# Two adaLN blocks with top-2 expert FFNs: the experts' constants added to the turned sum, and the gates turned later

## The chip, the cores and the metric

The kernel runs on one core of a Trainium2 chip, in fp32. The metric is device time in microseconds of one execution, over several runs: the median of three was 1825.71 us for the kernel before, from 1824.18 to 1827.39.

## The reference, cut to what matters

Two layers are run over x of 4 x 1024 x 256. Each has an attention stand-in (a Mamba-2 block in layer 0, a DeltaNet block in layer 1) and a mixture-of-experts FFN, both behind a layer norm with modulation and in front of a gated residual. The FFN, per token:

```
h      = x @ down_w + down_b                           # 256 -> 128
logits = x @ router_w + router_b - 1e-7 * cost
topv, topi = top_k(softmax(logits), 2);  gate = softmax(topv)
for k in 0, 1:                                         # the two chosen experts
    for e in 0..7:                                     # HID = 128,256,384,512,128,256,384,512
        hm  = h * onehot(topi[k])[e]                   # zero where e was not chosen
        acc = acc + (gelu(gelu(hm) @ w1[e] + b1[e]) @ w2[e] + b2[e])
    out = out + acc * gate[k]
out = out + 0.1 * (gelu(gelu(h) @ shared_w1 + shared_b1) @ shared_w2 + shared_b2)
out = out @ up_w + up_b + (gelu(x) @ core_w + core_b)
```

An expert that was not chosen still adds the constant gelu(b1) @ w2 + b2. So each token's sum has, beside the weighted expert outputs, a part that is linear in its gates: a vector of nine gate values (eight experts and a constant 1) times a 9 x 128 matrix, which the kernel calls `cw` and works out once per layer.

## The kernel before, in words

The 1024 positions are cut into eight blocks of 128; a block holds 128 positions of all four batches, 512 tokens, and row r of a block is batch r. For each block there are four pieces of work: Mamba (`attn0`), FFN of layer 0, DeltaNet (`attn1`), FFN of layer 1. Each engine has its own program, an instance of the same walk (`walk`, `beside`). An FFN is cut into 56 slots by `FFN_ORDER`; a Mamba part has 23 steps and a DeltaNet part 32. The tables AHEAD0 and AHEAD1, written out by hand, say how many FFN slots are issued ahead of each attention step. The main loop makes six turns. A turn has a Mamba half (step list of `attn0`, block i+1) and a DeltaNet half (`attn1`, block i). In each half the last slots of one FFN (TAIL, from slot 17) run first and then the first 17 slots of the other layer's FFN (HEAD). FIRST_AHEAD0 and SETUP_AHEAD1 serve the halves before the loop, LAST_AHEAD1 the one behind it; the last FFN of all runs alone. All engines follow the same order, and wait for each other by semaphores.

In an FFN, the hidden products (L1665) take one 128 x 128 weight tile and 512 tokens each, 21 tiles in all, written in turn to PSUM banks F0 and F1; ScalarE applies gelu (L890) into a ring of eight buffers, `u_ring`. The output products (L1689) take 128 tokens as the stationary operand and w2 as the moving one, and gather one unit (an expert, or the shared one) in bank F2 or F3. VectorE multiplies a unit by its gate and adds it to the sum `fo` (L1318, L1320; the shared one without a gate, L1313). The units come in the order 0, 1, shared, 3, 2, 4, 7, 5, 6. Tiles 4 to 7 of the hidden layer belong to expert 3, tiles 8 to 10 to expert 2.

The slot `gates` transposes the gates (128 tokens x 9 per row) into F0 (L1671), ScalarE copies them to `gatesT` (L901), 9 x 512. In the shared unit each of the four rows has one product of the shared expert (L1689) and then one of `gatesT` with `cw` (L1692), a contraction over nine partitions, in the same sum. The shared unit waits for `gatesT`. At the end `turn` transposes `fo` to F2 by four TensorE transposes (L1714), ScalarE copies that to `foT` (L906), and `up` multiplies it by up_w (L1721) into banks that hold the core products (L1708) already. Other lines that the prediction names: L1494 is a Mamba row's sum of squares on TensorE, behind ScalarE's squares (L818) and POOL's two additions (L679, L682); L1507 and L1513 are its products with the state; L1421 transposes of a norm; L1428 and L1604 a DeltaNet part's projections and attention products.

Of the kernel before, what the change touches and what calls it, by code (L numbers as in the profile page):

```python
# [22 lines left out]
P = 128  # L23
B = 4
# [30 lines left out]
SHARED = -1  # L55
UNITS = [0, 1, SHARED, 3, 2, 4, 7, 5, 6]

FFN_ORDER = ["down", (0, 1), (2, 3), 0, (4, 5), 1, (6, 7), "gates", SHARED, (8, 9), 3, (10, 11),  # L60
             2, "norm_sums", (12, 13), 4, (14, 15), "norm_root", (16, 17), 7, "norm_rows",
# [69 lines left out]
def program(nc, dram, out):  # L131
    ctx = ExitStack()
    with ctx:
# [1223 lines left out]
        def _(pe):  # L1357
# [274 lines left out]
            def ffn(y, blk, following, part=ALL):  # L1632
# [3 lines left out]
                for slot in FFN_SLOTS[part.start:part.stop]:  # L1636
# [13 lines left out]
                    elif slot[0] == "hidden":  # L1650
                        for j in slot[1:]:
# [10 lines left out]
                            if j >= 2:  # L1662
                                pe.wait_ge(*u_made[y](blk, j - 2))
                            c0 = hidden_w(j)
                            pe.matmul(F[j % 2][:, :], w[:, c0:c0 + P], gl[:, :], start=True, stop=True  # L1665
                                      ).then_inc(hid_raw[y].sem, 1)
                    elif slot == "gates":
                        pe.wait_ge(*gates_made[y](blk))
                        pe.wait_ge(*u_made[y](blk, 6))
                        for r in range(B):  # L1670
                            last = pe.transpose(F[0][0:GC, r * P:(r + 1) * P], gates[:, r, :], ident[:, :])  # L1671
                        last.then_inc(gates_turned[y].sem, 1)
                    elif slot[0] == "out":
                        n, r = slot[1:]
                        shared = UNITS[n] == SHARED
                        js = range(UNIT_FIRST[n], UNIT_FIRST[n] + UNIT_TILES[n])
                        if r == 0:
                            if n == 0:

                                pe.wait_ge(*rt_max[y](blk))  # L1680
                            if n >= 2:
                                pe.wait_ge(*fo_made[y](blk, n - 2))
                            if shared:
                                pe.wait_ge(*gatesT_made[y](blk))
                            pe.wait_ge(*u_made[y](blk, js[-1]))
                        t = slice(r * P, (r + 1) * P)
                        for j in js:
                            c0 = out_w(j)
                            last = pe.matmul(F[2 + n % 2][:, t], u[j % RING][:, t], w[:, c0:c0 + L],  # L1689
                                             start=(j == js[0]), stop=(j == js[-1] and not shared))  # L1690
                        if shared:
                            last = pe.matmul(F[2 + n % 2][:, t], gatesT[:, t], cw[y][:, :], start=False, stop=True)  # L1692
                        if r == B - 1:
# [17 lines left out]
                    elif slot == "turn":  # L1711
                        pe.wait_ge(*fo_made[y](blk, NE))
                        for r in range(B):
                            last = pe.transpose(F[2][:, r * P:(r + 1) * P], fo[:, r * P:(r + 1) * P], ident[:, :])  # L1714
                        last.then_inc(fo_turned[y].sem, 1)
# [33 lines left out]
def hidden_w(j):  # L1749
    t = expert_tile(j)  # L1750
    return W_S1 if t is None else W_E1 + t * P
# [8 lines left out]
def ffn_slots():  # L1760

    slots = []
    for step in FFN_ORDER:
# [4 lines left out]
        else:  # L1768
# [10 lines left out]

AHEAD0 = [5, 4, 5, 0, 0,  # L1780
          5, 1, 0, 6, 1, 6, 2,
          0, 0, 2, 3, 0, 1, 3,
          4, 5, 0, 3,
          ]
AHEAD1 = [1, 7, 9, 2, 0,
          4, 3, 3, 0, 2, 0, 0,
          3, 3, 1, 0, 2, 0, 1,
          0, 1, 1, 0, 0, 0, 3,
          0, 5, 5, 0, 0, 0]
FIRST_AHEAD0 = [2, 0, 7, 4, 4,  # L1790
                1, 2, 1, 2, 1, 2, 5,
                3, 1, 5, 1, 0, 5, 4,
                3, 1, 1, 1,
                ]
LAST_AHEAD1 = [1, 3, 5, 8, 2,
               4, 1, 0, 1, 7, 1, 1,
               0, 2, 1, 1, 1, 0, 1,
               2, 3, 4, 1, 2, 0, 0,
               0, 3, 1, 0, 0, 0]

# [7 lines left out]
SETUP_AHEAD1 = [0, 0, 1, 0, 0,  # L1808
                1, 1, 0, 0, 1, 0, 0,
                0, 0, 0, 1, 0, 0, 0,  # L1810
                0, 0, 0, 1, 0, 0, 0,
                1, 4, 1, 4, 2, 2]

# [86 lines left out]
```

## Time and profile before

| what | value |
|---|---|
| median of three runs | 1825.71 us |
| the profiled execution's own time | 1818.07 us |
| its span | 1816.3 us |
| TensorE, matrix products | 1577.5 us busy, 87% |
| TensorE, weight loads | 1115.3 us, 61% |
| VectorE | 1264.1 us, 70% |
| ScalarE | 735.3 us, 40% |
| GpSimd (POOL) | 250.8 us, 14% |
| mean granted TensorE clock | 0.945 of the full 2.4 GHz |

PE is TensorE's products and PEld its weight loads, which run beside them; DVE is VectorE, ACT ScalarE. Matrix products are pipelined, so a record's duration is longer than the distance to the next record; where several are merged into a row, the row starts with the first and ends with the last. The clock is given as a share of 2.4 GHz and is 1.00 or 0.50 at any moment. An fp32 product appears as two records, a transpose as one.

### The profile page before, as it was taken

What the parts mean: (1) busy time and instruction counts of PE and PEld (TensorE: products, weight loads), DVE (VectorE), ACT (ScalarE), POOL (GpSimd) and SP (SyncE); (2) the same over time, 40 slices, a digit from 0 to 9 for tenths busy, and PEclk for the clock granted to TensorE, in tenths of its full rate; (3) what the DMA queues carried; (4) which work ended last, traced back from release to release, by engine and by line L of the source; (5) the groups of instructions that cost most, each with busy time, mean ns of one, the idle gap of its engine ahead of it and who ended that gap; (6) DMA issues with size and microseconds to landing.
All of it is one profiled execution on the core that took longest, in us unless ns stands there. A gap on an engine that the chain in (4) does not pass through costs nothing.

```text
span 1816.3 us, 29437 instructions
## 1 busy us (share of the span) xinstructions
PE 1577.5 (87%) x10204; PEld 1115.3 (61%) x10204; DVE 1264.1 (70%) x3416; ACT 735.3 (40%) x1291; POOL 250.8 (14%) x358
## 2 busy tenths in 40 slices
PE   4776977799998899898998899998998989999968
PEld 3554654567666666556665666656665666665646
DVE  5795884588766986678765987758766887644642
ACT  0315422463444434453442634443443633434432
POOL 2150230013100230013200230003200131000000
PEclk8797987999999999999999999989998999999989
DMA  5131120012110211012110111001201111010010
GB/s 238 33 114 24 56 53 12 1 33 65 36 36 14 56 42 36 24 34 64 36 36 14 38 47 48 24 16 56 62 13 37 32 53 36 24 24 12 1 35 12
DMA packets 70271, 73.83 MB, mean 41 GB/s; under 512 B 4821, under 2 KB 63207, under 8 KB 69354
## 3 DMA queue, kind: packets, MB, share of 16 engines
q1 hardware_dynamic: 66666, 59.28, 10.2%
q0 software_dynamic: 3456, 12.58, 3.7%
q8 instruction: 92, 1.51, 0.3%
q14 instruction: 57, 0.47, 0.1%
HBM read 54.01 MB, written 5.26 MB: 33 GB/s over the span
## 4 chain that ended last, share of the span: by engine, by line
PE 63%; DVE 19%; issue 9%; ACT 6%; POOL 2%; DMA 0%; SPq 0%; DVEq 0%; POOLq 0%; ACTq 0%
PE F L1689 13%; PE F L1665 12%; PE A L1428 11%; PE F L1708 3%; PE A L1593 2%; DVE area_s L1110 2%; PE A L1584 2%; PE A L1604 2%; PE F L1692 2%; PE F L1428 2%; PE A L1496 2%; PE A L1513 1%; DVE area_s L1089 1%; PE F L1721 1%; PE A L1518 1%
## 5 line engine op out<-in xcount | busy, mean ns | idle before, releaser
L1689 PEld LDWEIGHTS F<-ffn_w,u_ring 128*128 128x128 f32 x2688 | 336.2, 194 | 94.0 <-issue 73.0
L1689 PE MATMUL F<-ffn_w,u_ring 128*128 128x128 f32 x2688 | 357.5, 280 | 21.3 <-issue 19.4
L1665 PE MATMUL F<-gl,ffn_w 128*128 128x512 f32 x672 | 335.7, 622 | 10.8 <-ACT u_ring L890 8.9
L890 ACT ACTIVATE u_ring<-F,ffn_c 128x512 f32<-128x512 f32 x336 | 225.1, 688 | 247.5 <-PE F L1665 245.7
L1665 PEld LDWEIGHTS F<-gl,ffn_w 128*128 128x128 f32 x672 | 118.5, 196 | 121.5 <-issue 86.2
L1320 DVE SCALAR_TENSOR_TENSOR fo<-F,gates,fo 128x128 f32<-128x128 f32 x448 | 125.8, 343 | 89.5 <-PE F L1689 86.1
L1428 PE MATMUL A<-hT,w_in 128*128 128x128 f32 (+1 forms) x704 | 159.6, 379 | 0.0
L709 POOL DMA_DIRECT2D x<-x x24 | 21.0, 874 | 838.5 <-DVE x L1054 656.7
L1428 PEld LDWEIGHTS A<-hT,w_in 128*128 128x128 f32 x704 | 103.7, 208 | 40.2 <-issue 40.0
L1428 PE MATMUL A<-lin_w,hT 128*128 128x512 f32 (+1 forms) x256 | 100.2, 521 | 20.3 <-DVE lst L1238 16.3
L1110 DVE TENSOR_TENSOR_SCAN area_s<-area_v,ident 128x256 f32<-128x256 f32 x96 | 94.4, 1042 | 0.0
L1428 PEld LDWEIGHTS A<-lin_w,hT 128*128 128x128 f32 x256 | 45.8, 196 | 56.0 <-issue 29.1
L861 ACT ACTIVATE tz<-A 128x512 f32<-128x512 f32 x32 | 19.1, 597 | 147.4 <-PE A L1604 147.4
L1199 DVE TENSOR_TENSOR xs<-A,rope 128x512 f32<-128x512 f32 x32 | 22.1, 692 | 72.5 <-PE A L1428 71.8
L751 ACT ACTIVATE hT<-A,mod_c 128x128 f32<-128x128 f32 x128 | 46.4, 468 | 61.7 <-PE A L1421 61.7
L1496 PE MATMUL A<-w_out,xs 128*128 128x256 f32 x256 | 63.1, 389 | 0.0
L751 ACT ACTIVATE hT<-F,mod_c 128x128 f32<-128x128 f32 x128 | 46.3, 470 | 41.2 <-PE F L1421 41.2
L1230 DVE TENSOR_TENSOR area_v<-A,upto 128x512 f32<-128x512 f32 x64 | 41.2, 685 | 30.7 <-PE A L1584 30.6
L1089 DVE SCALAR_TENSOR_TENSOR area_s<-area_v,mam_c,area_s 128x512 f32<-128x512 f32 x64 | 48.0, 751 | 18.0 <-ACT area_s L785 16.8
L1708 PE MATMUL F<-ffn_w,gh 128*128 128x256 f32 x256 | 58.6, 382 | 0.3 <-ACT hT L751 0.3
L1475 PE MATMUL A<-ident,xs 128*128 128x128 f32 x128 | 22.8, 307 | 38.0 <-DVE xs L1173 25.5
L818 ACT ACTIVATE ygq<-xs 128x512 f32<-128x512 f32 x32 | 20.2, 632 | 84.0 <-DVE xs L1153 84.0
(247 smaller groups left out, 2811.8 us busy)
## 6 DMA issues: line engine op xcount, KB each, us to landing
area_v<-decays SPq DMA_DIRECT2D x24, 512.0 KB, 3.7
x<-x POOLq DMA_DIRECT2D x24, 512.0 KB, 4.5
x<-gate_bias SPq DMA_DIRECT2D x21, 512.0 KB, 3.8
eb<-decays SPq DMA_DIRECT2D x64, 128.0 KB, 3.0
ffn_w<-in_ffn_w SPq DMA_DIRECT2D x2, 3232.0 KB, 16.3
x<-in_x SPq DMA_DIRECT2D x8, 512.0 KB, 5.1
ygq<-decays SPq DMA_DIRECT2D x8, 512.0 KB, 4.2
out<-x SPq DMA_DIRECT2D x8, 512.0 KB, 2.9
```

What stands on the lines that cost most here:

```text
L751: last = act.activation(hT[s][:, k, r * P:(r + 1) * P], bank[k][:, r * P:(r + 1) * P], ACT.Identity, scale=mod_c[g][:, 1, k, r:r + 1], bia ...
L890: act.activation(u[j % RING][:, :], F[j % 2][:, :], ACT.Gelu, bias=ffn_c[y][:, col:col + 1]).then_inc(u_made[y].sem, 1)
L1089: c.step(dve, blk, dve.scalar_tensor_tensor(o, src[:, :, k:k + P], w[k], o, ALU.mult, ALU.add))
L1110: last = dve.tensor_tensor_scan(seg[:, q:q + 2 * P], src[:, q:q + 2 * P], ident2[:, :], 0.0, ALU.mult, ALU.add)
L1230: dve.tensor_tensor(v3(am[k], 4), v3_(A[k][:, :], 4), bc(upto[:, :].unsqueeze(1), P, 4, P), ALU.mult).then_inc(am_made.sem, 1)
L1320: last = dve.scalar_tensor_tensor(fo[:, w], src[:, w], gates[:, r, e:e + 1], fo[:, w], ALU.mult, ALU.add)
L1428: last = pe.matmul(dst, lhs(k), rhs(k), start=(k == 0), stop=(k == KD - 1))
L1496: last = pe.matmul(bank[:, 0:D], yg_of[r][:, m, :], w_out[:, m, :], start=(m == 0), stop=(m == 3))
L1584: last = pe.matmul(A[q][:, n * D:(n + 1) * D], qkT[32 * q:32 * q + 32, 2 + n, :], qpar[32 * q:32 * q + 32, n, :, :], start=True, stop=True)
L1665: pe.matmul(F[j % 2][:, :], w[:, c0:c0 + P], gl[:, :], start=True, stop=True).then_inc(hid_raw[y].sem, 1)
L1689: last = pe.matmul(F[2 + n % 2][:, t], u[j % RING][:, t], w[:, c0:c0 + L], start=(j == js[0]), stop=(j == js[-1] and not shared))
L1708: pe.matmul(o, ghT[:, k, t], w[:, W_CORE + k * D:W_CORE + (k + 1) * D], start=(r % 2 == 0 and k == 0), stop=False, skip_group_check=True)
```

## The change

The nine-row products leave the shared unit. The constants are now added at the end, in `turn`: one product of 512 columns with `cw` as the stationary operand and `gatesT` as the moving one opens the sum in F2, and `fo` is added to it, turned, by four ordinary products with an identity matrix in place of four transposes. The slot `gates` moves from behind tiles 6 and 7 to behind tiles 8 and 9; its waits follow (tile 8's gelu in place of tile 6's; tile 10 waits for ScalarE's copy, since it writes to F0). The six tables of slots per step, of which one stays, are replaced.

```
-FFN_ORDER = ["down", (0, 1), (2, 3), 0, (4, 5), 1, (6, 7), "gates", SHARED, (8, 9), 3, (10, 11),
+FFN_ORDER = ["down", (0, 1), (2, 3), 0, (4, 5), 1, (6, 7), SHARED, (8, 9), "gates", 3, (10, 11),
...
                             if j >= 2:
                                 pe.wait_ge(*u_made[y](blk, j - 2))
+                            if j == 10:
+                                pe.wait_ge(*gatesT_made[y](blk))
...
                     elif slot == "gates":
                         pe.wait_ge(*gates_made[y](blk))
-                        pe.wait_ge(*u_made[y](blk, 6))
+                        pe.wait_ge(*u_made[y](blk, 8))
...
-                            if shared:
-                                pe.wait_ge(*gatesT_made[y](blk))
                             pe.wait_ge(*u_made[y](blk, js[-1]))
...
                             last = pe.matmul(F[2 + n % 2][:, t], u[j % RING][:, t], w[:, c0:c0 + L],
-                                             start=(j == js[0]), stop=(j == js[-1] and not shared))
-                        if shared:
-                            last = pe.matmul(F[2 + n % 2][:, t], gatesT[:, t], cw[y][:, :], start=False, stop=True)
+                                             start=(j == js[0]), stop=(j == js[-1]))
...
                     elif slot == "turn":
                         pe.wait_ge(*fo_made[y](blk, NE))
                         for r in range(B):
-                            last = pe.transpose(F[2][:, r * P:(r + 1) * P], fo[:, r * P:(r + 1) * P], ident[:, :])
+                            if r == 0:
+                                pe.matmul(F[2][:, :], cw[y][:, :], gatesT[:, :], start=True, stop=False, skip_group_check=True)
+                            last = pe.matmul(F[2][:, r * P:(r + 1) * P], fo[:, r * P:(r + 1) * P], ident[:, :], start=False,
+                                             stop=(r == B - 1), skip_group_check=True)
                         last.then_inc(fo_turned[y].sem, 1)
...
-AHEAD0 = [5, 4, 5, 0, 0,
-          5, 1, 0, 6, 1, 6, 2,
-          0, 0, 2, 3, 0, 1, 3,
-          4, 5, 0, 3,
+AHEAD0 = [6, 1, 7, 0, 2,
+          3, 0, 0, 6, 2, 6, 2,
+          0, 0, 3, 2, 0, 2, 4,
+          2, 5, 0, 3,
           ]
 AHEAD1 = [1, 7, 9, 2, 0,
-          4, 3, 3, 0, 2, 0, 0,
-          3, 3, 1, 0, 2, 0, 1,
-          0, 1, 1, 0, 0, 0, 3,
-          0, 5, 5, 0, 0, 0]
+          4, 3, 3, 0, 5, 0, 0,
+          0, 3, 1, 0, 2, 0, 1,
+          0, 1, 1, 0, 1, 0, 3,
+          0, 4, 5, 0, 0, 0]
...
 SETUP_AHEAD1 = [0, 0, 1, 0, 0,
-                1, 1, 0, 0, 1, 0, 0,
-                0, 0, 0, 1, 0, 0, 0,
-                0, 0, 0, 1, 0, 0, 0,
-                1, 4, 1, 4, 2, 2]
+                1, 1, 1, 1, 0, 0, 0,
+                0, 0, 0, 1, 0, 0, 1,
+                0, 3, 1, 0, 0, 0, 0,
+                0, 3, 1, 3, 1, 1]
```

FIRST_AHEAD0 and LAST_AHEAD1 are replaced likewise. In slots, the Mamba half's list read `... o6.3 core | turn up down | ...` around the steps of Mamba row 1 and reads `... o6.3 core turn | up down | ...` now (the bar is an attention step: the state products of row 1 at this place). At the half's end it read `gates | shared 0, 1, 2 | output row 3` with shared row 3 first in the next half, and reads `shared 0 | shared 1, 2, 3 | output row 3`, with tiles 8 and 9 and the gates first in the next half. In the last DeltaNet part `turn` and `up` stood on either side of a step and stand together now.

## Rows read from the trace of the kernel before

**Rows 1.** The page: busy time by engine, and the granted clock in 40 slices.
```profile
PE 1577.5 (87%) x10204; PEld 1115.3 (61%) x10204; DVE 1264.1 (70%) x3416; ACT 735.3 (40%) x1291; POOL 250.8 (14%) x358
...
PEclk8797987999999999999999999989998999999989
```

**Rows 2.** The page: the chain that ended last, shares of the span by engine.
```profile
PE 63%; DVE 19%; issue 9%; ACT 6%; POOL 2%; DMA 0%; SPq 0%; DVEq 0%; POOLq 0%; ACTq 0%
```

**Rows 3.** One line's instructions, L1657, once a turn: durations, first and last start.
```profile
L1657 PEldq FUSED_REGOPS  x6: 37/37/37, 434.4 to 1474.6; - x6
```

**Rows 4.** Windows, one turn of the loop: us, busy by engine, clock, DMA share, GB/s.
```profile
567.90:775.50 207.60, 188.10 (x1250) 132.72 (x1250) 153.28 (x417) 90.43 (x160) 28.78 (x39) 0.98 0.14 37
```

**Rows 5.** Timeline of TensorE, shared unit, Mamba half: start, duration, merged operations.
```profile
671.27 0.48 PE L1692 MATMUL F<-cw,gatesT 9*128 9x128 f32 x2
671.68 0.49 PE L1689 MATMUL F<-ffn_w,u_ring 128*128 128x128 f32 x2
672.10 0.48 PE L1692 MATMUL F<-cw,gatesT 9*128 9x128 f32 x2
...
673.35 0.38 PE L1494 MATMUL A<-ones,ygq 128*128 128x1 f32 x2
```

**Rows 6.** The chain in order of time, 640 to 790: start, duration, what.
```profile
678.11 3.57 PE F L1689 x32
...
684.26 0.87 PE A L1421 x8
...
702.77 1.72 PE F L1665 x4
```

**Rows 7.** Lines of TensorE: the nine-row products, count, busy us, mean ns.
```profile
L1692 PE MATMUL F<-cw,gatesT 9*128 9x128 f32 x128 | 34.2, 350 | 0.0
```

**Rows 8.** Timeline of TensorE, a projection between attention products, DeltaNet half.
```profile
729.08 1.98 PE L1428 MATMUL A<-lin_w,hT 128*128 128x512 f32 x4
731.00 0.43 PE L1604 MATMUL A<-area_s,v 128*32 128x128 f32 x8
```

**Rows 9.** Timelines of TensorE and ScalarE around the turn, Mamba half.
```profile
839.05 1.05 PE L1507 MATMUL A<-xs,state 128*128 128x128 f32 x8
...
840.80 0.60 PE L1714 MATMUL F<-ident,fo 128*128 128x128 f32 x4
...
842.09 1.99 PE L1721 MATMUL F<-ffn_w,gl 128*128 128x256 f32 x8 [0.69 <-ACT gl L906]
...
841.44 0.60 ACT L906 ACTIVATE gl<-F 128x512 f32<-128x512 f32 x1 [5.72 <-PE F L1714]
```

**Rows 10.** Timelines of TensorE and ScalarE around the gates, DeltaNet half.
```profile
762.25 0.61 PE L1671 MATMUL F<-ident,gates 128*9 128x128 f32 x4
...
763.62 0.46 PE L1689 MATMUL F<-ffn_w,u_ring 128*128 128x128 f32 x2 [0.77 <-issue]
...
762.95 0.57 ACT L901 ACTIVATE gatesT<-F 9x512 f32<-9x512 f32 x1
```

**Rows 11.** The waits: us in total, times, longest.
```profile
PE F L1689 <- issue: 19.4, 15, 2.7
```

**Rows 12.** Timelines of ScalarE and POOL ahead of Mamba's output row 3.
```profile
670.98 0.63 ACT L818 ACTIVATE ygq<-xs 128x512 f32<-128x512 f32 x1 [1.40 <-DVE xs L1153]
...
671.69 0.72 POOL L679 TENSOR_TENSOR ygq<-ygq 128x256 f32<-128x256 f32 x1 [1.48 <-ACT ygq L818]
672.49 0.52 POOL L682 TENSOR_TENSOR ygq<-ygq 128x128 f32<-128x128 f32 x1
```

**Rows 13.** Windows: three stretches of a Mamba half and one of the first DeltaNet part.
```profile
774.40:781.20 6.80, 5.73 (x12) 3.25 (x13) 3.77 (x19) 1.10 (x2) 0.69 (x1) 0.50 0.43 82
...
822.20:825.60 3.40, 3.36 (x16) 3.36 (x17) 3.40 (x8) 2.49 (x8) 1.04 (x1) 0.50 0.00 0
825.60:982.60 157.00, 141.69 (x1012) 101.00 (x1011) 113.42 (x306) 59.40 (x104) 22.96 (x26) 1.00 0.14 40
291.00:343.00 52.00, 40.57 (x302) 25.66 (x303) 28.79 (x66) 20.74 (x35) 0.00 (x0) 0.85 0.03 11
```

More of the change, by code:

```diff
@@ L1674, in ffn @@
                         n, r = slot[1:]
-                        shared = UNITS[n] == SHARED
                         js = range(UNIT_FIRST[n], UNIT_FIRST[n] + UNIT_TILES[n])
@@ L1778 @@
 ALL, HEAD, TAIL = range(len(FFN_SLOTS)), range(17), range(17, len(FFN_SLOTS))
-AHEAD0 = [5, 4, 5, 0, 0,
-          5, 1, 0, 6, 1, 6, 2,
-          0, 0, 2, 3, 0, 1, 3,
-          4, 5, 0, 3,
+AHEAD0 = [6, 1, 7, 0, 2,
+          3, 0, 0, 6, 2, 6, 2,
+          0, 0, 3, 2, 0, 2, 4,
+          2, 5, 0, 3,
           ]
 AHEAD1 = [1, 7, 9, 2, 0,
-          4, 3, 3, 0, 2, 0, 0,
-          3, 3, 1, 0, 2, 0, 1,
-          0, 1, 1, 0, 0, 0, 3,
-          0, 5, 5, 0, 0, 0]
[L1790 to L1793, printed above, removed]
-                ]
[L1795 to L1799, printed above, removed]
+          4, 3, 3, 0, 5, 0, 0,
+          0, 3, 1, 0, 2, 0, 1,
+          0, 1, 1, 0, 1, 0, 3,
+          0, 4, 5, 0, 0, 0]
+FIRST_AHEAD0 = [0, 1, 6, 5, 5,
+                1, 2, 1, 2, 1, 2, 6,
+                2, 1, 6, 0, 0, 4, 3,
+                5, 0, 2, 1,
+                ]
+LAST_AHEAD1 = [2, 2, 5, 8, 2,
+               4, 1, 2, 1, 7, 0, 0,
+               1, 2, 1, 1, 1, 0, 2,
+               1, 2, 4, 0, 3, 1, 1,
+               0, 2, 0, 0, 0, 0]
 SETUP_SLOTS = [7, 2]
```

## The prediction

> **What bounds the kernel now.** Read the page's engine totals first: TensorE is busy 87% of the span [rows 1], and it is at the full of its two clocks (2.4 GHz) in most slices. The chain of waits says the same less flatly: 63% of the span is TensorE, 19% VectorE, 9% time in which an engine waits for nothing shown [rows 2]. The loop makes six turns, 208.0 us apart (1474.6 less 434.4, over five) [rows 3], each with two FFNs beside a Mamba part and a DeltaNet part. In one turn TensorE is busy 188.1 of 207.6 us [rows 4]. So most places are paid in TensorE time, but some stretches are set by an attention's own chain over VectorE, ScalarE and GpSimd, and there a shorter FFN piece gives TensorE only a longer wait. The reader is to keep these two kinds apart.
>
> An fp32 matmul is two records. What counts is the distance between starts, not a record's duration. Ordinary 128-row, 128-column records stand 0.112 us apart (32 in 3.57 us) and transposes, one record each, 0.109 us (8 in 0.87 us) [rows 6].
>
> **The change part by part.** There are 16 FFNs, two layers by eight blocks.
>
> (A) The shared unit. Now 64 nine-row products, 128 records [rows 7], alternate with the 128-row ones. One row's pair of pairs takes 0.83 us (671.27 to 672.10; nine-row 0.41, 128-row 0.42) [rows 5], though four ordinary records would take 0.45. Four rows: 3.32 us. Left are eight ordinary records, 0.89 us. Gain 2.43 us, times 16: 38.9 us. At the lower clock it would be more; I leave that out.
> Each change between nine and 128 rows thus costs about 0.1 us of distance, and so does the second record behind it.
> The Trainium skill ("TensorE: Matmul & The Clock Gate", Why this matters for your kernels) says that a single matmul on 32 rows takes the same time as on 128. By that rule a nine-row record would cost what a 128-row one does; the trace disagrees, with 0.41 us for a pair in place of 0.22. What the whole would then come to is R3 below.
>
> (B) The turn. Four transposes (0.44 us) become one 512-column nine-row product and four identity products of two records. The profile has no 512-column nine-row product. Ordinary 512-column records stand 0.43 us apart (four in 1.72) [rows 6]; the nearest row is a product of four such records between operations on another shape of tile: 1.92 us to the next start (729.08 to 731.00), so 0.2 us of surcharge for both changes [rows 8]. I take the surcharge of (A): 0.09 going in, 0.53 between the two records, 0.52 to the next, and 0.21 + 7 x 0.112 = 0.99 for the eight identity records: 2.13 us, 1.70 more than now. The lower end has no surcharge: 2 x 0.43 + 8 x 0.112 - 0.44 = 1.3 us. The upper end is everything at half the clock, +3.4 us. I take 1.70, since (A)'s surcharge is measured on these two tiles: times 16, +27.2 us (bounds 21 and 54). The product stands behind the wait for `fo`, not ahead of it, so all of it is on the way to `foT`. At the very end of the kernel nothing hides it, but TensorE is never idle there for `fo` either.
>
> (C) Gates turned later. Now the four gate turns start at 762.25 and the next product at 763.62 [rows 10]: 1.37 us for 0.44 us of work, since ScalarE's copy ends at 763.52 and the shared unit needs it. By the order of the slots this happens at ten of the 16 places (the six DeltaNet halves of the loop, the first FFN of each layer, the last two runs). The wait list has them together with the five jumps of the loop: 15 waits, 19.4 us, the longest 2.7 [rows 11]. After the change unit 3 follows (32 records, 3.57 us [rows 6]) and only tile 10 asks for the copy, 0.57 us long [rows 10]: covered fully. Gain 10 x 0.93 = 9.3 us. If the cover went, it would come back whole. The added wait for tile 8 stands behind tile 9's product, as tile 6's behind tile 7's does now: nothing. Queued behind tile 10's wait on TensorE is everything, but it ended long before.
>
> (D) The tables. In the Mamba half `turn` and `up` stand together now, and 1.29 us pass from one to the other, 0.85 of it a wait for ScalarE's copy (`foT`, 0.60 us) [rows 9]. The new table puts the state products of row 1 between them (1.75 us: 839.05 to 840.80 for today's row 2, in the same rows). That takes 6 x 0.85 = 5.1 us off. In the table for the last DeltaNet part the opposite is done: +0.85. Together -4.2 us. No DMA is issued in the moved slots, and the norm slots, which hold POOL's add, move by a slot or two beside the same attention steps. In the table beside the first DeltaNet part TensorE runs at a mean clock of 0.85 and is idle 11.4 of 52 us [rows 13]; FFN pieces go there earlier. Bounds 0 and -6 us; I take 0, as I cannot see what they delay.
>
> (E) What is given back. At the end of the Mamba half three rows of the shared unit, 2.4 us, lie between output rows 2 and 3 (up to L1494 at 673.35) [rows 5]. Meanwhile ScalarE squares (670.98), POOL sums (671.69 and 672.49, to 673.01) [rows 12], and TensorE then needs that sum. So there is about 0.2 us of slack. With the new table the filler is 0.67 us and TensorE waits some 1.5 us. 6 x 1.5 = +9.0 us. What is late next is this sum, then the DeltaNet norm, which has units 3 and 2 as cover.
>
> Sum: -38.9 + 27.2 - 9.3 - 4.2 + 9.0 = **-16.2 us**. TensorE's work alone falls 0.73 us an FFN (11.7); the rest is waits. The turn of the loop gives 2 x 0.73 + 0.93 + 0.85 - 1.5 = 1.7 us. The profiled execution took 1818.07 us around its span of 1816.3; it would be 1801.9. The median of the runs shown is 7.6 us above the profiled execution, and I carry the difference over: 1825.7 - 16.2 = **1809.5 us**.
>
> **The rivals.**
> R1, the gain is hidden. If the DeltaNet halves are bound as (E)'s stretch is, the 1.7 us of three shared rows and the 0.93 us of (C) are swallowed there too: 6 x 2.6 = +15.8, and nothing is left: 1825. For it: 19% VectorE in the chain [rows 2]. Against: TensorE's busy share in the turn, and the wait in (C) stands ahead of the numerator products, with nothing of the attention named as late.
>
> R2, slower, by the clock. After the loop's jump, a wait of up to 2.7 us [rows 11], the clock is at 0.50 (1.2 GHz) for 6.8 us, and once more for 3.4 us at 822 [rows 13]. (E) makes a new wait of 1.5 us, and stretches with little filler stand on either side of it. If that brings one more stretch at 1.2 GHz of 6.8 us in each turn and at one end, each costs half, 3.4 us: 7 x 3.4 = 24, 1833. It decides from 16.2/7 = 2.3 us a turn, a stretch of 4.6 us. For it: three waits would stand close together. Against: in the 157 us behind, TensorE is idle for 15.3 us in pieces and the clock stays at 1.00 [rows 13].
>
> R3, nine rows cost no more than 128 and the surcharge is of something that stays. Then (A) gives 16 x 8 x 0.112 = 14.3, (B) costs its lower end, 21: TensorE's work grows by 6.7. With (C) and (D) at -13.5 and (E) at +9 that is +2: 1828. Against: [rows 5], where the same 128-row records are slow only beside nine-row ones.
> This is what the Trainium skill's sentence on 32 rows would make of the change.
>
> R4, the new tables do more than I can read. Removing waits at the first DeltaNet part (up to 6 us) and keeping (E) filled (9 us) gives -31: 1795.
>
> **How the numbers follow.** Forecast case 0.62 (own range 1802 to 1818), R1 0.14, R2 0.10, R3 0.03, R4 0.11. Within 0.2% is 3.65 us about 1825.7, which is what a measurement here can tell from no change. Faster: forecast 0.61, R4 0.11, a fifth of R1 0.03: 0.75. Same: the rest of R1, most of R3, 0.01 of the forecast: 0.14. Slower: R2 0.10 and 0.01 of R3: 0.11. The range of 8 in 10 is 1797 to 1825.
>
> **What would show each step.** (A) two records of the shared product 0.112 us apart, no nine-row line beside them; (B) the 512-column product's two records about 0.53 apart, 0.52 to the next, and about 2.1 us from its start to the next line; (C) no issue wait behind the gate turns; (D) `up` without a wait for `foT` in the loop; (E) about 1.5 us of TensorE waiting for POOL's sum ahead of the fourth output row. TensorE's records go from 10204 to 10172. The turn goes from 208.0 to about 206.3. The forecast fails if TensorE's waits grow by more than the work falls, or a third stretch at the lower clock shows in each turn.

## The result: 41 us faster, and outside the range

| kernel | median of the runs, us | ratio to before, 95% interval | its profiled execution, us (span) |
|---|---|---|---|
| before | 1825.66 (1824.18 to 1827.39) | | 1818.07 (1816.3) |
| after | 1784.4 (1783.58 to 1785.05) | 0.9779 (0.9768 to 0.9791) | 1785.05 (1783.3) |
| forecast | 1809.5 (1797 to 1825) | | 1801.9 |

The direction was right; the gain of 41.3 us is two and a half times the 16.2 that was forecast. The changed kernel's page, busy time by engine and the granted clock in 40 slices, against [rows 1]:

```profile
span 1783.3 us, 29391 instructions
...
PE 1549.6 (87%) x10172; PEld 1091.8 (61%) x10172; DVE 1265.2 (71%) x3416; ACT 736.8 (41%) x1291; POOL 252.3 (14%) x358
...
PEclk8698997999999999999999999999998999999989
```

TensorE is busy 27.9 us less, with the 32 records fewer that were forecast, and its share of the span is the same 87%. The mean granted clock rose from 0.945 to 0.956. If all the rest is at the upper of its two levels, 2 x (1 - clock) x span is the time spent at 1.2 GHz: 200 us before, 157 after.

So the 27.9 us are not all work. In the stretches at 1.2 GHz TensorE is busy 138.3 us before and 104.1 after (windows over these stretches alone). Work takes twice as long there: four 512-column records in a row take 3.57 us at 762.76 in the trace of after, where the clock is at 0.50, and 1.72 at full clock. Half of those busy times is thus an estimate of what the lower clock costs: 69 us before, 52 after. The 33.0 us between the two spans are then 10.8 of work (11.7 was forecast), 17.1 of clock and 5.2 of idle time of TensorE.

Once a turn, L1657 (durations, first and last start), against [rows 3]:

```profile
L1657 PEldq FUSED_REGOPS  x6: 37/37/37, 429.0 to 1452.6; - x6
```

A turn is (1452.6 - 429.0) / 5 = 204.7 us; it was 208.0, and 206.3 was forecast. I cut both traces at the start of each attention's norm (L1421 into bank A) to see where the 33.0 us between the two profiled executions lie:

| piece, us | before | after | difference |
|---|---|---|---|
| start and the first two halves | 262.3 | 263.9 | +1.6 |
| first DeltaNet half (from about 262) | 110.5 | 100.2 | -10.3 |
| the next six Mamba halves | 626.1 | 628.2 | +2.1 |
| five DeltaNet halves between these | 517.6 | 499.5 | -18.1 |
| last two pieces | 299.9 | 291.5 | -8.4 |

Nearly a third of it is in one half, beside the first DeltaNet part. With the old tables the edit alone takes 2.0 us off it (108.5 us in t_all_old, experiment 1); I had put the new table at 0 there, between bounds of 0 and -6. In the loop the whole gain is in the DeltaNet halves; the Mamba halves, with the wait of (E) in them, are no shorter than before.

TensorE's timeline of the changed kernel, at a turn of the sum and at the end of a Mamba half (start, duration, merged operations, what ended the wait):

```profile
621.77 1.12 PE L1712 MATMUL F<-gatesT,cw 9*128 9x512 f32 x2 [1.12 <-DVE fo L1320]
622.82 1.16 PE L1713 MATMUL F<-ident,fo 128*128 128x128 f32 x8
623.81 1.06 PE L1507 MATMUL A<-xs,state 128*128 128x128 f32 x8
624.71 1.02 PE L1513 MATMUL A<-th,bt 128*128 128x512 f32 x2
625.57 1.89 PE L1721 MATMUL F<-ffn_w,gl 128*128 128x256 f32 x8
...
660.26 0.83 PE L1688 MATMUL F<-ffn_w,u_ring 128*128 128x128 f32 x6
...
662.37 0.38 PE L1494 MATMUL A<-ones,ygq 128*128 128x1 f32 x2 [1.27 <-POOL ygq L682]
662.61 1.97 PE L1496 MATMUL A<-w_out,xs 128*128 128x256 f32 x8
664.42 1.88 PE L1667 MATMUL F<-gl,ffn_w 128*128 128x512 f32 x4
```

- From the 512-column product to the line behind the turn: 623.81 - 621.77 = 2.04 us. Forecast 2.13.
- State products now stand between `turn` and `up`, and `up` has no wait [rows 9].
- The wait of step (E) is there: 1.27 us ahead of L1494, where 1.5 was forecast.

The waits of the changed kernel (us in total, times, longest), against [rows 11]:

```profile
DVE rm L1276 <- ACT rt L894: 15.2, 3, 8.0
...
PE F L1667 <- issue: 11.0, 5, 2.7
...
PE A L1494 <- POOL ygq L682: 10.4, 7, 2.7
...
PE F L1712 <- DVE fo L1320: 6.7, 6, 1.1
...
PE F L1721 <- ACT gl L906: 2.1, 3, 0.7
```

and the same of the kernel before:

```profile
DVE rm L1276 <- ACT rt L894: 30.1, 9, 7.1
...
PE F L1721 <- ACT gl L906: 5.5, 8, 0.7
...
PE A L1494 <- POOL ygq L682: 2.7, 1, 2.7
```

Only the five jumps of the loop are left of the 15 issue waits. The first row is one that the prediction did not look at: VectorE in the router's arithmetic, waiting for ScalarE's exponential. Six of its nine waits are gone, one for each turn.

### The profile page after: what moved, and what is told of

Read it like the earlier page. It is cut to its first block and busy times, and to the rows that moved or that the text cites. A ratio compares the mean times of both kernels' runs of the same rounds, so it can differ in the third digit from the quotient of the medians.

```text
span 1783.3 us, 29391 instructions
## 1 busy us (share of the span) xinstructions
PE 1549.6 (87%) x10172; PEld 1091.8 (61%) x10172; DVE 1265.2 (71%) x3416; ACT 736.8 (41%) x1291; POOL 252.3 (14%) x358
## 3 DMA queue, kind: packets, MB, share of 16 engines
q1 hardware_dynamic: 66666, 59.28, 10.4%
## 5 line engine op out<-in xcount | busy, mean ns | idle before, releaser
L1688 PEld LDWEIGHTS F<-ffn_w,u_ring 128*128 128x128 f32 x2688 | 328.7, 193 | 66.1 <-issue 40.9
L1688 PE MATMUL F<-ffn_w,u_ring 128*128 128x128 f32 x2688 | 344.4, 278 | 7.4 <-DVE rt L1270 4.0
L1428 PE MATMUL A<-hT,w_in 128*128 128x128 f32 (+1 forms) x704 | 153.5, 368 | 0.0
L1428 PEld LDWEIGHTS A<-hT,w_in 128*128 128x128 f32 x704 | 97.4, 197 | 34.0 <-issue 33.9
L1428 PE MATMUL A<-lin_w,hT 128*128 128x512 f32 (+1 forms) x256 | 100.2, 521 | 15.7 <-DVE lst L1238 11.6
L906 ACT ACTIVATE gl<-F 128x512 f32<-128x512 f32 x16 | 9.6, 599 | 109.9 <-PE F L1713 109.9
```

Of the source, the lines that this page charges most:

```text
L1428: last = pe.matmul(dst, lhs(k), rhs(k), start=(k == 0), stop=(k == KD - 1))
```

## The experiments

Differences against "after" are between medians (1784.4); the intervals of the ratios put some 3 to 6 us on each. Where busy, idle or clock time of a variant is given, it is from its one profiled execution.

**1. Edit or tables?** The changed kernel with its five old tables, and the kernel before with the five new ones. The diff of t_all_old begins so, and t_all_new's is its reverse:

```diff
-AHEAD0 = [6, 1, 7, 0, 2,
-          3, 0, 0, 6, 2, 6, 2,
-          0, 0, 3, 2, 0, 2, 4,
-          2, 5, 0, 3,
+AHEAD0 = [5, 4, 5, 0, 0,
+          5, 1, 0, 6, 1, 6, 2,
+          0, 0, 2, 3, 0, 1, 3,
+          4, 5, 0, 3,
...
```

> The changed kernel with all five slot tables of the kernel before. Theory M (the FFN's edit and the tables each carry part: the edit pays in TensorE work and the gates' wait, the tables in waits of VectorE that my forecast priced at nothing): the edit alone gives -11.7 (work) and -9.3 (gates), and gives back up to 9 at the Mamba half's end, so 1812 to 1816. Rival W (all of it is TensorE work and the gates' wait, dearer than I sized them): 1784 to 1789, as the change itself. Rival T (the tables carry nearly all): 1822 to 1826.

> The kernel before with only the five new tables. M: about 1826 less 27, the part that the edit does not explain, 1799, or up to 1812 if a part of it needs the shorter shared unit. W: 1822 to 1830. T: 1786 to 1792.

t_all_old: 1803.98, ratio 0.9891 (0.9859 to 0.9924), own profile 1803.16. t_all_new: 1810.41, ratio 0.9914 (0.9883 to 0.9946), own profile 1819.16. So by the runs the tables are worth 19.6 us in the changed kernel and 13 to 16 in the one before (13.3 by the medians, 15.7 by the ratio), and the edit about 20 with old tables (0.0109 of 1825). I had the tables at 4.2. The time of t_all_old, 1804, lies below the 1812 to 1816 expected of it and outside both rivals. One warning lies in t_all_new: by its profile there is no gain at all (1819.16 against 1818.07), while its runs gain. The profiled execution had a mean clock of 0.944 and the three others 0.947 to 0.951.

**2. Which entry of the tables?** In the old AHEAD0, tiles 2 and 3 are issued after the attention's next step; in the new one a step earlier, so the router's logits stand ahead of row 2's product on VectorE. q_router_late puts that one entry back:

```diff
-          0, 0, 3, 2, 0, 2, 4,
+          0, 0, 3, 2, 0, 1, 5,
```

t_loop_old puts back all of AHEAD0 and AHEAD1, t_setup_old only SETUP_AHEAD1:

```diff
-                1, 1, 1, 1, 0, 0, 0,
-                0, 0, 0, 1, 0, 0, 1,
-                0, 3, 1, 0, 0, 0, 0,
-                0, 3, 1, 3, 1, 1]
+                1, 1, 0, 0, 1, 0, 0,
+                0, 0, 0, 1, 0, 0, 0,
+                0, 0, 0, 1, 0, 0, 0,
+                1, 4, 1, 4, 2, 2]
```

> The changed kernel with one slot moved in the loop's Mamba half: tiles 2 and 3, and with them VectorE's router arithmetic, are issued one attention step later, behind the state products of row 2, as in the kernel before. M: VectorE then waits again about 2 us for ScalarE's exponential, once a turn, in a stretch where VectorE sets the pace: 6 x 1.9 = 11 us slower, 1795. Rival (that wait is off the path): 1784 to 1787.

> The changed kernel with the loop's two tables as before. M: the edit alone takes 2.1 us off a turn of the loop (measured with all tables old: 205.9 to 208.4 a turn) and both together 3.4, so the loop's tables carry about 1.5 to 2 us a turn: 9 to 12 us slower than the change, 1793 to 1797. Rival (the tables of the loop carry all 20 us that the edit does not): 1803.

> The changed kernel with the old table beside the first DeltaNet part only. M: the new table fills TensorE's idle places there, and I priced that at nothing; the trace of after has this half 10.3 us shorter, of which the edit explains about 3: 1789 to 1792. Rival (it is the edit, or the clock's dips fall elsewhere by chance): 1783 to 1786.

q_router_late: 1794.5, +10.1 us, ratio 0.983 (0.980 to 0.986). Its waits:

```profile
DVE rm L1276 <- ACT rt L894: 31.0, 9, 8.0
```

The nine waits of before are back from one moved step. VectorE's timeline shows what moved. Before, with nothing between the subtraction and the reduction over the exponential:

```profile
650.75 0.19 DVE L1270 TENSOR_TENSOR rt<-rt,rm 128x32 f32<-128x32 f32 x1
...
653.60 0.19 DVE L1276 TENSOR_REDUCE rm<-rt 128x4 f32<-128x32 f32 x1 [2.65 <-ACT rt L894]
```

after, with two operations of the attention in that gap:

```profile
640.73 0.80 DVE L1270 TENSOR_TENSOR rt<-rt,rm 128x32 f32<-128x32 f32 x1
641.46 0.68 DVE L1147 TENSOR_TENSOR xs<-A,eb 128x512 f32<-128x512 f32 x1
642.17 0.69 DVE L1149 TENSOR_TENSOR xs<-xs,xd 128x512 f32<-128x512 f32 x1
642.90 0.19 DVE L1276 TENSOR_REDUCE rm<-rt 128x4 f32<-128x32 f32 x1
```

Six times 2.65 is 15.9 us of VectorE standing still with attention work queued behind it; 10.1 of them reach the end. The moved slot takes tiles 2 and 3 of TensorE along, but its path to the end is VectorE: in the six Mamba halves TensorE is idle 12.1 us more than in after and does the same work, and the waits of TensorE that grow are for what VectorE and, behind it, POOL make: `fo` (L1688 on L1318, 2.9 to 10.4 us), `x` (L1507 on L1137, 1.2 to 5.5) and `th` (L1513 on L649, 7.4 to 10.9).

t_loop_old: 1803.07, +18.7, ratio 0.989 (0.9868 to 0.9912). t_setup_old: 1789.39, +5.0, ratio 0.9806 (0.9785 to 0.9828). Together they are 23.7, where all five tables are worth 19.6; the intervals do not tell these apart, and they do not quite separate t_setup_old from after (0.9768 to 0.9791), though its four runs (1786.36 and more) all lie above those of after. The setup table goes with the clock. Windows of 291 to 360 (us, busy by engine, granted clock, DMA share, GB/s), before:

```profile
291.00:360.00 69.00, 54.36 (x417) 35.49 (x417) 39.70 (x113) 27.57 (x45) 0.00 (x0) 0.86 0.03 8
```

after:

```profile
291.00:360.00 69.00, 55.43 (x444) 35.43 (x445) 44.07 (x134) 31.89 (x50) 0.86 (x1) 0.93 0.04 10
```

t_setup_old:

```profile
291.00:360.00 69.00, 55.01 (x422) 36.15 (x422) 39.22 (x112) 27.36 (x45) 0.00 (x0) 0.87 0.03 9
```

With the new table TensorE has 27 records more in the same 69 us than before, 22 more than in t_setup_old, and the clock is at 0.93 instead of 0.86 or 0.87. The whole half is 100.2 us with the new table and 106.5 with the old one. Over the whole execution t_setup_old has no more idle time than after (233.3 us against 233.7), but TensorE is busy at 1.2 GHz for 117.0 us instead of 104.1: by the same estimate 6.5 us of clock. In q_router_late it is the other way round: 11.1 us more idle time and 1.0 of clock.

**3. The same entry on the kernel before.**

```diff
-          0, 0, 2, 3, 0, 1, 3,
+          0, 0, 2, 3, 0, 2, 2,
```

> The kernel before with one slot moved in the loop's Mamba half: tiles 2 and 3 and the router arithmetic one attention step earlier, ahead of the state products of row 2. M: 6 x 1.9 = 11 us faster than the kernel before, 1815. Rival (off the path, or given back by the next wait): 1822 to 1828.

1822.0, ratio 0.9989 (0.9973 to 1.0004): nothing that can be told from no change. The waits of L1276 did go, from 30.1 us to this:

```profile
DVE rm L1276 <- ACT rt L894: 16.8, 3, 7.9
```

But the half behind gave it back. Windows of one DeltaNet half and the Mamba half after it, kernel before:

```profile
476.30:579.70 103.40, 92.90 (x676) 63.42 (x676) 65.86 (x208) 41.82 (x73) 1.72 (x2) 0.97 0.12 32
579.70:684.10 104.40, 95.41 (x579) 69.51 (x577) 87.50 (x211) 48.66 (x88) 27.06 (x37) 0.98 0.16 44
```

and with the entry moved:

```profile
476.40:582.20 105.80, 95.27 (x676) 65.55 (x675) 65.86 (x208) 41.80 (x73) 1.73 (x2) 0.94 0.12 31
582.20:683.60 101.40, 94.05 (x579) 67.90 (x576) 87.74 (x211) 48.76 (x88) 27.62 (x37) 1.00 0.17 45
```

Mamba -3.0 us, DeltaNet +2.4, with the clock at 0.94 there instead of 0.97. It is so in all of the loop: the six Mamba halves lose 14.8 us, 11.5 of them idle time of TensorE, and the five DeltaNet halves gain 9.1, with the time that the clock costs up by 10.4 by the estimate from the busy time at 1.2 GHz; the rest of the gain goes in the pieces before and behind the loop. In the changed kernel the same step kept its gain (experiment 2). So what the removed wait is worth depends on the kernel around it, and here it was the clock that took it back. Why the clock fell is not isolated.

**4. Are nine rows dear in themselves?** p_rows128_before keeps the old order and all 64 products, but over 128 rows, with zeros below row 8 (the two small loads of b2rows go last among the first loads for it, as in every kernel here with 128 rows; its time to the first DeltaNet norm is 261.8 us, 262.3 before); n_no_constants leaves the nine-row products out, so its output lacks the experts' constants.

```diff
-        cw = [sb(f"cw{y}", GC, L) for y in range(2)]
+        cw = [sb(f"cw{y}", P, L) for y in range(2)]
...
-        gatesT = sb("gatesT", GC, B * P)
+        gatesT = sb("gatesT", P, B * P)
...
+            clear(gatesT[:, :])
+            for y in range(2):
+                clear(cw[y][:, :])
```

```diff
-                                             start=(j == js[0]), stop=(j == js[-1] and not shared))
-                        if shared:
-                            last = pe.matmul(F[2 + n % 2][:, t], gatesT[:, t], cw[y][:, :], start=False, stop=True)
+                                             start=(j == js[0]), stop=(j == js[-1]))
```

> The kernel before, with the nine-row products written over all 128 rows (gatesT and cw are zero below row 8; the two small loads of b2rows go last among the first loads). Theory S (each exchange of a nine-row and a 128-row tile costs about 0.1 us of distance, and a nine-row record's follower too): a row of the shared unit takes 0.45 us in place of 0.83, 1.5 us an FFN, 24 us over sixteen, less up to 7 at the Mamba half's end: 1800 to 1807. Rival (nine rows cost what 128 do, and the 0.83 has another cause, such as the change of operand tiles): 1822 to 1828, with 0.83 us kept in the trace.

> The kernel before with the nine-row products left out (the experts' constants are missing from the output); the wait for the gates' copy stays. It is step A alone, upper part: 16 x 2.43 = 39 us of TensorE distance, less 9 given back at the Mamba half's end: 30 us faster than before, 1795. K (with the nine-row records also go stretches at 1.2 GHz, worth 5 to 15 us): 1782 to 1790.

> The changed kernel with the 512-column product over 128 rows (gatesT and cw zero below row 8). S: 0.19 us less in the product, 0.1 to 0.2 in what follows and precedes it, 0.35 us an FFN: 5 to 6 us faster than the change, 1778 to 1780. Rival (no surcharge by rows): 1783 to 1786.

p_rows128_before: 1788.3, ratio 0.9813 (0.9785 to 0.984). That is most of the gain of the change, for more rows of zeros and no new order, and more than the expected 1800 to 1807. Its timeline (line numbers are 7 higher):

```profile
661.87 0.38 PE L1696 MATMUL F<-ffn_w,u_ring 128*128 128x128 f32 x2
662.09 0.39 PE L1699 MATMUL F<-cw,gatesT 128*128 128x128 f32 x2
662.31 0.39 PE L1696 MATMUL F<-ffn_w,u_ring 128*128 128x128 f32 x2
```

0.22 us from pair to pair, where [rows 5] has 0.41 and 0.42. The same products in the same places: so the surcharge belongs to the nine rows beside 128, which settles R3 against it. Removed are 16 x (3.32 - 16 x 0.112) = 24 us of distance; the ratio gives 34. The other 10 us are of the clock: in the profiled execution its mean is 0.959, some 146 us at 1.2 GHz instead of 200, while TensorE is idle 8.4 us more than before, not less. The account doesn't close: TensorE is busy 90.9 us at 1.2 GHz instead of 138.3, which by the estimate alone is 23.7 us, and 24 of distance and 24 of clock less 8 of idle time would be 40, where the spans differ by 32.9. Its four runs took 1785 us at 0.959 (two of them) and 1791 and 1792 at 0.953 and 0.952.

n_no_constants: 1786.66, ratio 0.9786 (0.977 to 0.9803). It has 14.3 us of TensorE work less than p_rows128_before (16 x 8 x 0.112) and is 1.6 us faster by the medians and 4.9 by the ratios, whose intervals overlap; by the profiled executions it is 5.2 us slower. Its mean clock is lower:

```profile
core 0: 1788.6 us, clock 0.948
```

against p_rows128_before's

```profile
core 0: 1783.4 us, clock 0.959
```

In these two executions that is 186 and 146 us at 1.2 GHz. Over four runs each the mean clock is 0.9505 and 0.9558, some 177 and 158 us: 19 us less with the zeros, of which half at most is lost time, 10 us. A second part is a wait: without the constants the filler ahead of output row 3 is shorter, and TensorE waits there for POOL's sum:

```profile
PE A L1494 <- POOL ygq L682: 10.4, 7, 2.7
```

against 6.4 us in seven waits in p_rows128_before. In the two profiled executions TensorE is idle 6.5 us less with the zeros, and its busy time at 1.2 GHz is 90.9 us instead of 122.5, 15.8 us of clock by the estimate. So the products over zeros cost much less than their 14.3 us there, partly as filler in a wait and partly with a clock that held longer. Why it held is not isolated: whether any work at that place would do it, or the zeros matter, no run here tells.

p_rows128_after gives the one 512-column product 128 rows: 1779.93, ratio 0.9758 (0.9739 to 0.9777), 4.5 us less, as its span is (1778.8 against 1783.3), though the intervals overlap a little. In the trace a turn in the Mamba half goes from 2.04 us to 1.85, in the DeltaNet half from 2.04 to 1.95; over the sixteen that is 2.9 us, the surcharge that is left in (B). The rest is within the noise.

**5. Is work in the turn paid in full?** p_product_twice issues the new product twice, the second standing for both:

```diff
+                                pe.matmul(F[2][:, :], cw[y][:, :], gatesT[:, :], start=True, stop=False, skip_group_check=True)
```

> The changed kernel with the 512-column nine-row product issued twice in each turn (the second starts the sum anew, so the sum is the same): about 1.05 us more TensorE work, 16 times. P (TensorE work there is paid in full): 14 to 19 us slower than the change, 1798 to 1803. Rival (the Mamba half's copy is hidden by an attention chain): half of it, 1791 to 1794. Clock: more nine-row work may bring further stretches at 1.2 GHz.

1802.55, ratio 0.9882 (0.9855 to 0.9908): +18.2 us. By (B)'s 0.53 a record 16 x 2 records would be 17 us; in the trace the second product adds less, 0.86 us to most turns (2.90 us for 2.04), some 14 us in all. Yes, in full at the least.

**6. Was the move of the gates needed?** g_gates_early:

```diff
-FFN_ORDER = ["down", (0, 1), (2, 3), 0, (4, 5), 1, (6, 7), SHARED, (8, 9), "gates", 3, (10, 11),
+FFN_ORDER = ["down", (0, 1), (2, 3), 0, (4, 5), 1, (6, 7), "gates", SHARED, (8, 9), 3, (10, 11),
...
-                            if j == 10:
+                            if j == 8:
...
-                        pe.wait_ge(*u_made[y](blk, 8))
+                        pe.wait_ge(*u_made[y](blk, 6))
```

> The changed kernel with the gates slot back behind tiles 6 and 7, tile 8 waiting for the copy. The shared unit no longer needs the copy, so its eight records (0.9 us) cover it: my step C says the move itself is worth little once the constants are in the turn, 1784 to 1787. Rival (the place of the gates carries the 9 us of C): 1791 to 1795.

1783.66, ratio 0.9773 (0.9749 to 0.9796): 0.7 us from after, inside the noise. Its waits behind the gates:

```profile
PE F L1688 <- issue: 12.6, 5, 2.9
```

Five here too, the loop's jumps alone. What took the ten waits of step (C) away is that the shared unit no longer reads the turned gates; in this kernel it is itself the cover for ScalarE's copy. Moving the gates added nothing that these runs can tell.

**7. Can (E)'s wait be filled?** f_tiles89_ahead puts tiles 8 and 9 (four records of 512 columns) ahead of output row 3. The same slots move in the DeltaNet half, to between the numerator's and the last transposes:

```diff
-ALL, HEAD, TAIL = range(len(FFN_SLOTS)), range(17), range(17, len(FFN_SLOTS))
+ALL, HEAD, TAIL = range(len(FFN_SLOTS)), range(18), range(18, len(FFN_SLOTS))
...
-AHEAD0 = [6, 1, 7, 0, 2,
+AHEAD0 = [5, 1, 7, 0, 2,
...
-          2, 5, 0, 3,
+          2, 5, 0, 4,
...
-AHEAD1 = [1, 7, 9, 2, 0,
+AHEAD1 = [0, 7, 9, 2, 0,
...
-          0, 4, 5, 0, 0, 0]
+          0, 4, 5, 0, 1, 0]
...
-                0, 3, 1, 3, 1, 1]
+                0, 3, 1, 3, 1, 2]
```

> The changed kernel with HEAD one slot longer: tiles 8 and 9 ahead of Mamba's output row 3, and in the DeltaNet half between the numerator's and the last transposes. E (these are waits of TensorE that filler can use): 1.4 us a turn at the Mamba half's end and up to 1.5 at the DeltaNet half's: 8 to 17 us faster, 1768 to 1776. Rival (the attention's chain sets the pace, or ScalarE's gelus come ahead of its copies): 1780 to 1790.

1764.77, ratio 0.9673 (0.965 to 0.9696), 19.6 us less than after and a little below the 1768 to 1776 expected: more than the wait of 10.4 us itself. L1494's waits fall to 2.7 us in one. But this is only half of it: by the profiled executions the six Mamba halves gain 9.8 us, 7.5 of them idle time, and the five DeltaNet halves 8.8, which is what the clock gives back there by the estimate (9.1). The edit touches both halves, so the two gains are not taken apart. The mean clock is 0.961.

**8. Combinations.** f_order builds on the kernel before: constants over 128 rows in the shared unit, the new tables, the order below, and tile 8 waiting for ScalarE's copy. t_new_rows128 is p_rows128_before with the new tables, q_early_rows128 the same with the entry of experiment 3.

```diff
-UNITS = [0, 1, SHARED, 3, 2, 4, 7, 5, 6]
+UNITS = [0, 1, 3, SHARED, 2, 4, 7, 5, 6]
...
-FFN_ORDER = ["down", (0, 1), (2, 3), 0, (4, 5), 1, (6, 7), "gates", SHARED, (8, 9), 3, (10, 11),
+FFN_ORDER = ["down", (0, 1), (2, 3), 0, (4, 5), 1, (6, 7), "gates", 3, (8, 9), SHARED, (10, 11),
```

> The kernel before with nine-row products over 128 rows, the new tables, and the shared unit behind unit 3 (order 0, 1, 3, shared, 2, ...; gates behind tiles 6 and 7, then unit 3, tiles 8 and 9, shared). The constants stay in the shared unit, 0.89 us an FFN, and the turn stays four transposes: 0.42 us less TensorE work an FFN than the 128-row form of the change (7 us), and unit 3 fills the wait at the Mamba half's end (8 us): 1765 to 1775. Rival (the longer piece ahead of output row 3 or of the numerators delays the attention): 1780 to 1790.

> The kernel before with 128-row constants products and the five new tables. If the tables' gain is their own: 13 us faster than the 128-row kernel, 1775. Rival (they fit the edited kernel, where the gates are away and the turn is longer): 1784 to 1790.

> The kernel before with 128-row constants products and the router arithmetic one step earlier in the Mamba half. On the kernel before this move took 2.1 us off the Mamba half but gave it back in the DeltaNet half, behind further stretches at 1.2 GHz. K2 (it was given back through the clock only): 8 to 12 us faster than the 128-row kernel, 1777 to 1780. Rival (the DeltaNet half gives it back whatever the clock): 1785 to 1790.

f_order: 1784.22, ratio 0.9772 (0.9747 to 0.9798), 4 us behind the same tables with the old order (t_new_rows128: 1780.36, ratio 0.9751, 0.9735 to 0.9767), which the intervals don't separate. The 1765 to 1775 expected of it failed all the same: L1501's wait for POOL's sum is down to 2.7 us in one, and nothing came of it. Why is not settled. t_new_rows128 is 8 us ahead of p_rows128_before, so the tables gain without the moved product too, though less than the 13 expected. q_early_rows128: 1785.0 (1774.39 to 1787.89), ratio 0.976 (0.9728 to 0.9793), 3.3 us ahead of p_rows128_before, which the intervals don't separate; 8 to 12 were expected. Its DeltaNet halves come in two lengths, at two clocks:

```profile
477.30:580.30 103.00, 92.75 (x676) 64.07 (x674) 65.89 (x208) 41.78 (x72) 1.73 (x2) 0.95 0.12 31
...
681.40:782.30 100.90, 91.40 (x676) 62.91 (x674) 65.70 (x208) 41.67 (x72) 1.72 (x2) 0.97 0.12 32
```

The same work takes 2.1 us more at 0.95 than at 0.97.

**9. The best of it.** f_best is the changed kernel with experiment 7's slots and the constants over 128 rows.

> The changed kernel with HEAD one slot longer (tiles 8 and 9 ahead of output row 3) and the 512-column product over 128 rows. Each alone gave 19.6 and 4.5 us against the change. Additive: 1760. Rival (the shorter turn only lengthens a wait): 1764 to 1767.

1757.92 (1755.15 to 1758.42), ratio 0.9626 (0.961 to 0.9642): 26.5 us less than after and 68 less than before. Its timeline at the end of a Mamba half:

```profile
653.63 0.83 PE L1695 MATMUL F<-ffn_w,u_ring 128*128 128x128 f32 x6
654.29 1.88 PE L1674 MATMUL F<-gl,ffn_w 128*128 128x512 f32 x4
...
656.01 0.28 PE L1501 MATMUL A<-ones,ygq 128*128 128x1 f32 x2
656.15 1.97 PE L1503 MATMUL A<-w_out,xs 128*128 128x256 f32 x8
```

Two hidden products, 1.72 us together, stand where 1.27 us of wait were, and POOL's sum is no longer waited for there.

## Why the prediction fell short

The miss is 25.1 us. It falls into a part of the level and a part of the sum; the sum by profiled executions was to be 1801.9 and came out at 1785.05. The step that failed is (D), and with it the clock, for which the sum has no term. (D) put the tables at 4.2 us; they measured 18.1, of which 10.1 hang on a wait of VectorE for ScalarE that was not looked at and 5.0 on the setup table that was put at 0. The clock's part, by an estimate from the traces, is 17.1 of the 33.0 us between the two spans.

| part | forecast | measured | miss |
|---|---|---|---|
| level: median less profiled execution | +7.6 | -0.65 | 8.3 |
| edit, tables old (A, B, C, E) | -12.0 | -14.9 (t_all_old's profile) | 2.9 |
| tables (D and the rest) | -4.2 | -18.1 (from there to after's profile) | 13.9 |

The same profiled executions, with TensorE's busy time, the part of it that lies at 1.2 GHz (half of which is the estimate of what the clock costs), and its idle time, in us:

| kernel | busy | of it at 1.2 GHz | idle |
|---|---|---|---|
| before | 1577.5 | 138.3 | 238.9 |
| t_all_old | 1560.0 | 123.5 | 241.4 |
| after | 1549.6 | 104.1 | 233.7 |

So the edit took 10.1 us of work and 7.4 of clock off and added 2.5 of idle time, and the tables took 9.7 of clock and 7.7 of idle time. Work and idle time together fell by 16.0 us, where the sum says 16.2; the 17.1 of the clock are beyond it. That the two figures without the clock agree so well is in part luck: the terms that made them up did not come true.

-.** "I carry the difference over" failed. The kernel before took 1818.07 in its profiled execution, less than in any timed run of the result (1824.18 at the least), and its median was 1823.7 to 1825.5 in each later set of runs too. t_all_new shows the difference the other way (1819.16 against 1810.41); in the other changed kernels it is between -4.5 and +3.7 us, in most of them under 2. In t_all_new a lower clock goes with the slower profile; in the kernel before the clock does not tell it (0.945, where timed runs with 0.944 to 0.946 took 1820 to 1826). A difference between one profile and a median belongs into the range, not into the forecast, and it was 8 us here.
- **(A) held.** Eight records in 0.89 us, no nine-row line beside them, and the surcharge is shown by experiment 4. But the clock was thought of only as what makes the same gain larger ("At the lower clock it would be more; I leave that out"), and in R2 as a loss. What the sum left at nothing is that the time at 1.2 GHz itself can fall: by 43 us in the profiled executions, and in experiment 4 removing 24 us of distance brought 34.
- **(B) held in size** (2.04 us for 2.13), and experiment 5 shows that it is paid in full. Not foreseen: in the Mamba half the turn now stands early enough to wait for `fo`, 6.7 us in six waits; the prediction speaks of `fo` only for the end of the kernel, where the waits list has none.
- **(C) held in size, wrong in cause.** The ten waits are gone and with them 8.4 us (19.4 to 11.0; 9.3 forecast), but experiment 6 shows that the move of the gates was not needed for it.
- **(D) is the step that failed, with the clock.** Its reading of `up` held: 5.5 us in eight waits are 2.1 in three, 3.4 us for the forecast 5.1 less 0.85. But I read the tables only for what TensorE waits for. VectorE's wait for ScalarE's exponential, 30.1 us in the list of waits, was worth 10.1 by experiment 2. TensorE's own waits name it only at one remove, as waits for VectorE's `fo` and `x` and POOL's `th`. And "I take 0, as I cannot see what they delay" for the setup table was 5.0, inside the bounds of 0 to -6; the window of [rows 13] with 11.4 us of idle time and 0.85 of clock was its sign, and what the table gave back was clock, 6.5 us by the estimate. The three add to 18.5 against 18.1 measured, but that is in part chance: experiment 3 shows that such shares are not independent.
- **(E) held:** L1494's waits went from 2.7 us in one to 10.4 in seven, and 7.7 more is what was priced at 9.0. Experiment 7 takes these 7.7 away again.

The rivals: R1 is out, since nothing was swallowed in the DeltaNet halves: they gained 18.1 us. R2 is out: one turn of the six has a third stretch at 1.2 GHz (3.4 us each at 946, 967 and 1032, 10.2 together), but the time there fell as a whole. R3 is out by experiment 4. R4 ("the new tables do more than I can read", 1795) named the part that failed, but with two reasons of which only the first, the first DeltaNet part, came true; (E) was not filled. With the edit and the router's wait it went beyond it.

What stays open: why the clock's stretches fall where they do, and so why it holds longer with the changed kernel and with zero-padded products than with none; whether f_order is slower at all; and how the gain of the tables in the kernel before (13 to 16 us by the runs, none by the profile) divides.

## What to carry to other kernels

When an order of slots changes, go through the waits of every engine in an in-order queue, not those of the bounding one alone: a wait of VectorE on ScalarE with other work queued behind it cost 10 us that TensorE's lines showed only as small waits for VectorE and POOL. Before a short product is moved to save a change of shape, pad it to the shape of its neighbours with zeros: that alone brought 34 us here, where the whole change brought 41. And fill a wait with whole work of the same engine from behind it: in experiment 7 it gave back the wait, and the time at 1.2 GHz fell with it. Give the clock a term in the sum, or a place in the range, when much idle time or work moves: here it was half of the measured gain.

## What the runs showed of the hardware

- A product's cost hangs on its neighbours. A nine-row pair beside 128-row pairs takes 0.41 us, the same over 128 rows 0.22.
The Trainium skill ("TensorE: Matmul & The Clock Gate", Why this matters for your kernels) gives a single product on 32 rows the time of one on 128; in a stream of mixed shapes this trace does not agree, and what such a product takes alone no run here shows.
- Loads of weights overlap products of the same 128 rows: 1549.6 us of PE and 1091.8 of PEld lie in a span of 1783.3, and almost all of both is over 128 rows.
The Trainium skill ("TensorE: Matmul & The Clock Gate", Part 3, The mechanism) says that a load overlaps products in flight only where their groups of rows differ, and names beside it loads into a background weight buffer. The page of the profile does not agree with the first; it cannot show whether it is the second.
- More work can leave the time nearly as it is: with 14.3 us of products over zeros the kernel of experiment 4 took 1.6 us more by the medians and 5.2 less by the profiled executions, with some 19 us less at 1.2 GHz and 4.0 less of waiting for POOL. It isn't so everywhere: some 14 us of doubled product in the turn cost 18.2.
- The time at 1.2 GHz is no constant of the kernel. It was 200 us before and 157 after, and moving one slot of the kernel before took it from 200 to 218 (clock 0.940), by the estimate 10 us of clock, which took most of the 14.8 us back that the Mamba halves had gained.
